# A two-layer graph kernel: rows are normalised first and scaled from the result, and one group's moments are computed earlier

## The chip, the core and the metric

The kernel runs on one core of a Trainium2 chip. The core has a matrix engine (TensorE, "PE" in the profile), two elementwise engines (VectorE, "DVE", and ScalarE, "ACT"), GpSimd ("POOL") and a queue engine (SyncE, "SP") that issues most DMA transfers. Each engine works through its own list of instructions in order. They meet only at semaphores: an instruction raises one when it is done, and another engine's instruction waits for a value. The metric is the device time of one execution in microseconds, median over several runs.

## The reference

The inputs are x (4096 x 128), a sparse matrix adj (4096 x 4096, stored dense), 4096 eigenvalues, a scalar t, a weight W (128 x 128) and a bias b. Cut to what is computed:

```python
# layer 0: spectral filter, adj is used as evecs
x_spec = einsum('nk,nc->kc', adj, x)
out = einsum('nk,kc->nc', adj, exp(-evals * max(t, 1e-8))[:, None] * x_spec)
x = layernorm(x + out)
# layer 1: normalised adjacency
d = rowsum(adj) ** -0.5            # 0 where the row sum is 0
h = (d[:, None] * adj * d[None, :]) @ x
x = layernorm(x + (h @ W.T + b))
```

So there are three products with the 64 MB matrix: adj^T x, adj (coefs x_spec), and adj (d x). The third needs d times the normalised rows; the rows themselves are needed again for the residual of layer 1.

## The kernel before

**Units.** Each pass streams adj in 64 units of 128 x 2048 numbers, 1 MB each; units 0 to 63 are pass 0, 64 to 127 pass 1, 128 to 191 pass 2. Per unit SyncE loads `raw`, ScalarE makes the high part (`high`, a rounded copy, line 284 for passes 1 and 2), VectorE the low part (`low` = raw - high, line 594), and TensorE does twelve matmuls of 512 columns: four of high with stat_low (line 467), four of high with stat_high (line 470), four of low with stat_high (line 476). There are 7 `raw`, 6 `high` and 5 `low` buffers: high part u waits until TensorE is done with unit u-6, low part u with u-5, and load u waits for low part u-7.

**Groups.** The 32 tiles of 128 rows form 8 groups of 4 tiles. In passes 1 and 2 unit s of a pass is group s // 8 and PSUM bank s % 8, up to the last two groups, whose units are interleaved from unit 180 on so that the banks end one after another; unit 180 is the first of group 7, and the first bank's end. TensorE can start a group only when stat_high and stat_low of its rows are there (`stat_ready`, raised by line 601).

**From pass 1 to pass 2.** For group g in pass 2 the chain is: VectorE adds the residual into `nodes` (`add_residual`), takes moments of the rows (`row_stats`: four bn_stats, four bn_aggr, var_eps, lines 649 to 654), GpSimd raises var_eps to -0.5 (`rstd`, line 571), VectorE makes `shift` = -mean x rstd (line 658), `d_rstd` = rstd x d (line 661) and `d_shift` = shift x d (line 663) and raises `scales_ready`; these three are the function `scales`. ScalarE then makes `scaled` = nodes x d_rstd + d_shift, one ACTIVATE for each of four tiles (`scale`, line 328), and from it stat_high (line 301); VectorE makes stat_low from both (line 601). Apart from this ScalarE normalises `nodes` in place with rstd and shift (`normalise`, line 338) and raises `normed`, upon which VectorE adds the bias (`add_bias`, line 669).

**The order.** Every engine's order is written out by hand in loops over units u, with tests such as u % 8 == 6 that say behind which unit's part a group's step stands. Where the text says "place 6" it means a unit with u % 8 == 6. For groups 3 to 6 ScalarE makes `scaled` behind the high part at place 6 and normalises behind that at place 7; VectorE takes moments behind the low part at place 1 and calls `scales` behind place 4, adds the previous group's bias behind place 5, and makes stat_low behind place 7. Group 2 has `scaled` at place 7. Group 7 has `scales` behind low part 179, `scaled` behind high part 181, the bias of group 6 and stat_low behind low part 181.

**The tail.** When a bank of pass 2 ends, ScalarE evacuates it, TensorE multiplies it with W ("weighing", line 526), VectorE multiplies by d and adds the residual (line 675) and takes moments, and ScalarE normalises; each such step of VectorE stands behind one more low part.

Of the kernel before, what the change touches and what calls it, by code (L numbers as in the profile page):

```python
# [5 lines left out]
def spectral_gcn_kernel(  # L6
# [92 lines left out]
    with ctx:  # L99
        def sb(name, shape, dt=fp32):  # L100
            return ctx.enter_context(nc.sbuf_tensor(name, shape, dt))
# [34 lines left out]
        d_rstd = sb("d_rstd", [P, GROUPS, GROUP])  # L136
        d_shift = sb("d_shift", [P, GROUPS, GROUP])
# [38 lines left out]
        scaled_ready = sem("scaled_ready")  # L176
# [87 lines left out]
        def _(act):  # L264
# [58 lines left out]
            def scale(g):  # L323
                act.wait_ge(scales_ready, g + 1)
                if g:
                    act.wait_ge(stat_ready, 2 * GROUPS + g)
                for m in range(GROUP):
                    last = act.activation(scaled[:, m, :], nodes[:, g * GROUP + m, :], ACT.Identity,  # L328
                                          bias=d_shift[:, g, m:m + 1], scale=d_rstd[:, g, m:m + 1])
                last.then_inc(scaled_ready, 1)  # L330
                act.wait_ge(scaled_ready, g + 1)
                stat_high_part(2 * GROUPS + g)

            def normalise(c, members=range(GROUP)):
                g = c % GROUPS
                for m in members:
                    rows = nodes[:, g * GROUP + m, :]
                    last = act.activation(rows, rows, ACT.Identity, bias=shift[:, c, m:m + 1],  # L338
                                          scale=rstd[:, c, m:m + 1])
                return last  # L340

# [27 lines left out]
            for k in range(BANKS):  # L369
                if k < TURNED:  # L370
                    evacuate(BANKS + k)
                if k == 3:
                    scale(0)
                if k == 5:
                    normalise(0).then_inc(normed, 1)
                split_high(PASS + LAST + HIGHS + k)
            for u in range(2 * PASS + HIGHS, ends[0] + HIGHS):
                split_high(u)
                g = (u - 2 * PASS) // BANKS + 1
                if g < GROUPS - 1 and u % BANKS == (7 if g == 2 else 6):  # L380
                    scale(g)
                if g < GROUPS - 1 and u % BANKS == 7:
                    normalise(g).then_inc(normed, 1)
                if u == 2 * PASS + LAST - 3:
                    scale(GROUPS - 1)
                if u == 2 * PASS + LAST - 2:
                    normalise(GROUPS - 1).then_inc(normed, 1)
# [192 lines left out]
        def _(dve):  # L580
# [44 lines left out]
            def read_spectrum(k):  # L625
# [4 lines left out]
                else:  # L630
                    dve.wait_ge(blocks_moved, 16 * MOVES)
                    dve.tensor_tensor(by_block(spectrum(k)), moved[:, :, k - TURNED],  # L632
# [23 lines left out]
            def scales(c):  # L656
# [3 lines left out]
                if c < GROUPS:  # L660
                    dve.tensor_tensor(d_rstd[:, c, :], rstd[:, c, :], d_inv[:, tiles_of(c)], ALU.mult)
                    step_done(last)
                    last = dve.tensor_tensor(d_shift[:, c, :], shift[:, c, :], d_inv[:, tiles_of(c)], ALU.mult)  # L663
# [108 lines left out]
            for k in range(BANKS):  # L772
# [9 lines left out]
                if k == 1:  # L782
                    scales(0)
                if k == 4:
                    stat_low_part(2 * GROUPS)
                if k == 6:
                    dve.wait_ge(bank_read, BANKS + 2)
                    row_stats(1).then_inc(var_ready, 1)
            dve.wait_ge(small_loaded, 16)
            for u in range(2 * PASS + LOWS, ends[0] + LOWS + 1):  # L790
# [15 lines left out]
                if u % BANKS == (5 if g < 3 else 4) and g < GROUPS - 1:  # L806
                    scales(g)
# [81 lines left out]
```

## Time and profile before

| | |
|---|---|
| runs | 553.08, 553.04, 552.28 us, median 553.04 |
| the profiled execution | 549.3 us, span 547.5 us from first to last instruction |
| mean granted TensorE clock | 0.998 of 2.4 GHz |
| TensorE busy | 535.6 us (98%), 2396 matmuls |
| VectorE busy | 508.7 us (93%), 550 instructions |
| ScalarE busy | 438.9 us (80%), 536 instructions |
| GpSimd busy | 50.7 us (9%) |
| DMA | 209.26 MB, mean 382 GB/s |
| normalising, line 338 | 62 ACTIVATEs, 481 ns each |
| scaled rows, line 328 | 32 ACTIVATEs, 483 ns each |

A busy share is an average over stages. It says which engine has little idle time in all, not which one is waited for in a given stretch; for that the timelines of the engines are laid side by side. In a timeline, equal instructions that follow each other are one row with a count, and a number in brackets is the time that the engine stood idle before the row, with the instruction that ended it. An instruction's duration is a little longer than the distance to its successor's start, since they overlap. DMA transfers are shown only through the instructions that wait for them.

### The profile page before, as it was taken

What the parts mean: (1) busy time and instruction counts of PE and PEld (TensorE: products, weight loads), DVE (VectorE), ACT (ScalarE), POOL (GpSimd) and SP (SyncE); (2) the same over time, 40 slices, a digit from 0 to 9 for tenths busy, and PEclk for the clock granted to TensorE, in tenths of its full rate; (3) what the DMA queues carried; (4) which work ended last, traced back from release to release, by engine and by line L of the source; (5) the groups of instructions that cost most, each with busy time, mean ns of one, the idle gap of its engine ahead of it and who ended that gap; (6) DMA issues with size and microseconds to landing.
All of it is one profiled execution on the core that took longest, in us unless ns stands there. A gap on an engine that the chain in (4) does not pass through costs nothing.

```text
span 547.5 us, 6668 instructions
## 1 busy us (share of the span) xinstructions
PE 535.6 (98%) x2396; PEld 442.7 (81%) x2396; DVE 508.7 (93%) x550; ACT 438.9 (80%) x536; POOL 50.7 (9%) x26
## 2 busy tenths in 40 slices
PE   6999999999999999999999999999999999999995
PEld 4788888888888888888888888888888888888884
DVE  5999988898899887999999998998999999999997
ACT  6999988778776856877777777959889798889664
POOL 0000000000000000220000000220220220220353
PEclk9999999999999999999999999999999999999999
DMA  8999999999999999999999999999999999999312
GB/s 335 417 421 419 418 420 419 418 420 422 418 420 421 402 249 418 420 422 421 422 420 422 421 422 421 421 365 294 420 419 422 417 414 393 384 388 411 157 61 94
DMA packets 32961, 209.26 MB, mean 382 GB/s; under 512 B 4000, under 2 KB 4896, under 8 KB 8736
## 3 DMA queue, kind: packets, MB, share of 16 engines
q1 hardware_dynamic: 32208, 207.59, 94.2%
q10 hardware_dynamic: 720, 1.25, 0.6%
q8 instruction: 19, 0.31, 0.2%
q14 instruction: 14, 0.11, 0.1%
HBM read 203.57 MB, written 2.10 MB: 376 GB/s over the span
## 4 chain that ended last, share of the span: by engine, by line
PE 92%; DVE 5%; DMA 1%; issue 1%; ACT 1%; POOL 0%; POOLq 0%; DVEq 0%; ACTq 0%
PE bank L476 20%; PE bank L467 20%; PE bank L470 20%; PE bank L425 11%; PE bank L434 10%; PE bank L430 10%; DVE low L594 2%; DVE nodes L675 1%; DVE stats L649 1%; DMA nodes<-in_x_dram 1%; DVE moments L652 0%; POOL rstd L571 0%; PE bank L526 0%; ACT high L284 0%; PE bank L449 0%
## 5 line engine op out<-in xcount | busy, mean ns | idle before, releaser
L594 DVE TENSOR_TENSOR low<-raw,high 128x2048 fp32r<-128x2048 f32 (+1 forms) x264 | 441.0, 1707 | 27.6 <-ACT high L280 14.1
L284 ACT ACTIVATE high<-raw 128x2048 fp32r<-128x2048 f32 x128 | 240.9, 1910 | 41.6 <-DMA raw<-in_adj_t_dram 32.9
L280 ACT ACTIVATE high<-raw 128x512 fp32r<-128x512 f32 (+1 forms) x136 | 136.2, 1003 | 23.6 <-DMA raw<-in_adj_dram 23.4
L476 PE MATMUL bank<-low,stat_high 128*128 128x512 f32 x508 | 136.9, 391 | 0.0
L467 PE MATMUL bank<-high,stat_low 128*128 128x512 f32 x508 | 135.9, 389 | 0.0
L470 PE MATMUL bank<-high,stat_high 128*128 128x512 f32 x508 | 135.8, 389 | 0.0
L467 PEld LDWEIGHTS bank<-high,stat_low 128*128 128x128 f32 x508 | 95.3, 188 | 20.0
L470 PEld LDWEIGHTS bank<-high,stat_high 128*128 128x128 f32 x508 | 95.3, 188 | 19.9
L476 PEld LDWEIGHTS bank<-low,stat_high 128*128 128x128 f32 x508 | 94.6, 188 | 19.5 <-DVE low L594 0.4
L425 PE MATMUL bank<-high,stat_high 128*128 128x512 f32 x248 | 79.0, 393 | 5.6 <-ACT high L280 5.6
L434 PE MATMUL bank<-low,stat_high 128*128 128x512 f32 x248 | 78.9, 393 | 0.0
L430 PE MATMUL bank<-high,stat_low 128*128 128x512 f32 x248 | 78.8, 392 | 0.0
L571 POOL TENSOR_TENSOR rstd<-var_eps,minus_half 128x4 f32<-128x4 f32 x15 | 40.9, 2725 | 263.6 <-DVE var_eps L654 263.6
L425 PEld LDWEIGHTS bank<-high,stat_high 128*128 128x128 f32 x248 | 47.0, 190 | 15.7 <-issue 5.3
L434 PEld LDWEIGHTS bank<-low,stat_high 128*128 128x128 f32 x248 | 46.9, 189 | 11.1 <-DVE low L594 1.2
L430 PEld LDWEIGHTS bank<-high,stat_low 128*128 128x128 f32 x248 | 47.0, 189 | 9.6
L338 ACT ACTIVATE nodes<-nodes,shift,rstd 128x128 f32<-128x128 f32 x62 | 25.5, 481 | 5.4 <-DVE shift L658 4.5
L568 POOL TENSOR_TENSOR row_pow<-row_safe,minus_half 128x32 f32<-128x32 f32 x1 | 7.4, 7422 | 227.5 <-DVE row_safe L766 227.5
L328 ACT ACTIVATE scaled<-nodes,d_shift,d_rstd 128x128 f32<-128x128 f32 x32 | 13.2, 483 | 16.1 <-DVE d_shift L663 16.1
L280 ACT ACTIVATION_READ_ACCUMULATOR high<-raw 128x1 f32 x136 | 25.2, 185 | 0.0
L313 ACT ACTIVATE evac<-bank 128x512 f32<-128x512 f32 x11 | 6.5, 594 | 9.4 <-PE bank L476 6.9
L301 ACT ACTIVATE stat_high<-scaled 128x512 fp32r<-128x512 f32 x15 | 9.5, 634 | 5.2 <-DVE scaled L632 3.5
(68 smaller groups left out, 135.8 us busy)
## 6 DMA issues: line engine op xcount, KB each, us to landing
raw<-in_adj_t_dram SPq DMA_DIRECT2D x128, 1024.0 KB, 11.7
raw<-in_adj_dram SPq DMA_DIRECT2D x61, 1024.0 KB, 14.1
moved<-blocks SPq DMA_DIRECT2D x32, 96.0 KB, 5.4
nodes<-in_x_dram SPq DMA_DIRECT2D x7, 256.0 KB, 14.4
out_dram<-nodes SPq DMA_DIRECT2D x7, 256.0 KB, 2.0
raw<-in_adj_dram SPq DMA_DIRECT2D x3, 512.0 KB, 8.1
raw<-in_adj_dram SPq DMA_DIRECT2D x2, 256.0 KB, 3.7
raw<-in_adj_dram ACTq DMA_DIRECT2D x2, 256.0 KB, 5.4
```

The costliest lines, as they stand in the source:

```text
L280: act.activation(high[u % HIGHS][:, cols], raw[u % RAWS][:, cols], ACT.Copy, accum_out=row_parts[:, tile:tile + 1, h * HALF_BANKS + p])\
L284: act.activation(high[u % HIGHS][:, cols], raw[u % RAWS][:, cols], ACT.Copy)\
L328: last = act.activation(scaled[:, m, :], nodes[:, g * GROUP + m, :], ACT.Identity, bias=d_shift[:, g, m:m + 1], scale=d_rstd[:, g, m:m + 1])
L338: last = act.activation(rows, rows, ACT.Identity, bias=shift[:, c, m:m + 1], scale=rstd[:, c, m:m + 1])
L425: pe.matmul(psum[h * HALF_BANKS + q][:, :], s_high, a_high[:, cols], start=(tile == 0), stop=False)
L430: pe.matmul(psum[h * HALF_BANKS + q][:, :], s_low, a_high[:, cols], start=False, stop=False)
L434: mm = pe.matmul(psum[h * HALF_BANKS + q][:, :], s_high, a_low[:, cols], start=False, stop=False)
L467: pe.matmul(psum[k][:, :], s_low[:, m, :], a_high[:, cols], start=(g == 0 and m == 0), stop=False)
L470: pe.matmul(psum[k][:, :], s_high[:, m, :], a_high[:, cols], start=False, stop=False)
L476: mm = pe.matmul(psum[k][:, :], s_high[:, m, :], a_low[:, cols], start=False, stop=(g == GROUPS - 1 and m == GROUP - 1))
L571: pool.tensor_tensor(rstd[:, c, :], var_eps[:, c, :], minus_half[:, 0:GROUP], ALU.pow)\
L594: dve.tensor_tensor(low[u % LOWS][:, cols], raw[u % RAWS][:, cols], high[u % HIGHS][:, cols].bitcast(fp32), ALU.subtract).then_inc(low_rea ...
```

## The change

`d_rstd` and `d_shift` are gone, and with them two small VectorE instructions and one wait in each of eight groups. ScalarE normalises a group's rows first, now in a function `next_rows`, and then makes `scaled` from the normalised rows with `d_inv` alone: a Copy with one per-partition scale in place of an Identity with a per-partition scale and bias. In groups 3 to 6 `next_rows` stands behind the high part at place 5 and `scale` behind that at place 6; in group 7 they stand behind high parts 180 and 181; in group 2 both behind place 7; in group 0 both ahead of high part 129; in group 1 ahead of and behind high part 134. VectorE's moments of group 1 move from k = 6 to k = 3 of the loop over low parts 125 to 132, its `scales` from behind low part 133 to k = 6. The coefficient product of pass 1 also waits for the previous group's stat_low.

```diff
-            def scale(g):
-                act.wait_ge(scales_ready, g + 1)
-                if g:
-                    act.wait_ge(stat_ready, 2 * GROUPS + g)
-                for m in range(GROUP):
-                    last = act.activation(scaled[:, m, :], nodes[:, g * GROUP + m, :], ACT.Identity,
-                                          bias=d_shift[:, g, m:m + 1], scale=d_rstd[:, g, m:m + 1])
-                last.then_inc(scaled_ready, 1)
-                act.wait_ge(scaled_ready, g + 1)
-                stat_high_part(2 * GROUPS + g)
...
+            def next_rows(g):
+                act.wait_ge(scales_ready, g + 1)
+                normalise(g).then_inc(rows_ready, 1)
+                act.wait_ge(rows_ready, g + 1)
+
+            def scale(g):
+                if g:
+                    act.wait_ge(stat_ready, 2 * GROUPS + g)
+                for m in range(GROUP):
+                    tile = g * GROUP + m
+                    last = act.activation(scaled[:, m, :], nodes[:, tile, :], ACT.Copy, scale=d_inv[:, tile:tile + 1])
+                last.then_inc(normed, 1)
+                act.wait_ge(normed, g + 1)
+                stat_high_part(2 * GROUPS + g)
...
                 if k == 3:
+                    next_rows(0)
                     scale(0)
-                if k == 5:
-                    normalise(0).then_inc(normed, 1)
                 split_high(PASS + LAST + HIGHS + k)
+            next_rows(1)
             for u in range(2 * PASS + HIGHS, ends[0] + HIGHS):
                 split_high(u)
                 g = (u - 2 * PASS) // BANKS + 1
+                if g < GROUPS - 1 and u % BANKS == (7 if g == 2 else 5):
+                    next_rows(g)
                 if g < GROUPS - 1 and u % BANKS == (7 if g == 2 else 6):
                     scale(g)
-                if g < GROUPS - 1 and u % BANKS == 7:
-                    normalise(g).then_inc(normed, 1)
+                if u == 2 * PASS + LAST - 4:
+                    next_rows(GROUPS - 1)
                 if u == 2 * PASS + LAST - 3:
                     scale(GROUPS - 1)
-                if u == 2 * PASS + LAST - 2:
-                    normalise(GROUPS - 1).then_inc(normed, 1)
...
                     dve.wait_ge(blocks_moved, 16 * MOVES)
+                    dve.wait_ge(stat_ready, GROUPS + k)
...
-                if c < GROUPS:
-                    dve.tensor_tensor(d_rstd[:, c, :], rstd[:, c, :], d_inv[:, tiles_of(c)], ALU.mult)
-                    step_done(last)
-                    last = dve.tensor_tensor(d_shift[:, c, :], shift[:, c, :], d_inv[:, tiles_of(c)], ALU.mult)
                 last.then_inc(scales_ready, 1)
...
                 if k == 1:
                     scales(0)
+                if k == 3:
+                    dve.wait_ge(bank_read, BANKS + 2)
+                    row_stats(1).then_inc(var_ready, 1)
                 if k == 4:
                     stat_low_part(2 * GROUPS)
                 if k == 6:
-                    dve.wait_ge(bank_read, BANKS + 2)
-                    row_stats(1).then_inc(var_ready, 1)
+                    scales(1)
...
-                if u % BANKS == (5 if g < 3 else 4) and g < GROUPS - 1:
+                if u % BANKS == (5 if g == 2 else 4) and 1 < g < GROUPS - 1:
                     scales(g)
```

The first place is ScalarE's list around the scales of group 3. Before (the high parts are those of units 149, 150, 151; the last number in raw_loaded is the buffer, unit modulo 7):

```order
L284 ACTIVATE high<-raw 128x2048 [waits products_done,raw_loaded2_0]
L284 ACTIVATE high<-raw 128x2048 [waits products_done,raw_loaded3_0]
L328 ACTIVATE scaled<-nodes,d_shift,d_rstd 128x128 [waits stat_ready,scales_ready]
L328 ACTIVATE scaled<-nodes,d_shift,d_rstd 128x128 x3
L301 ACTIVATE stat_high<-scaled 128x512 [waits products_done,scaled_ready]
L284 ACTIVATE high<-raw 128x2048 [waits products_done,raw_loaded4_0]
L338 ACTIVATE nodes<-nodes,shift,rstd 128x128 x4
```

ScalarE's list at the same place in the changed kernel:

```order
L282 ACTIVATE high<-raw 128x2048 [waits products_done,raw_loaded2_0]
L325 ACTIVATE nodes<-nodes,shift,rstd 128x128 [waits scales_ready]
L325 ACTIVATE nodes<-nodes,shift,rstd 128x128 x3
L282 ACTIVATE high<-raw 128x2048 [waits products_done,raw_loaded3_0,rows_ready]
L339 ACTIVATE scaled<-nodes,d_inv 128x128 [waits stat_ready]
L339 ACTIVATE scaled<-nodes,d_inv 128x128 x3
L299 ACTIVATE stat_high<-scaled 128x512 [waits products_done,normed]
L282 ACTIVATE high<-raw 128x2048 [waits products_done,raw_loaded4_0]
```

The high part of unit 150 (raw_loaded3) stood ahead of the instruction that waits for scales_ready; it now stands behind it, and the four normalising instructions stand ahead of both the scaled rows and the high part of unit 151 (raw_loaded4). The same holds for groups 4 to 7.

The second place is VectorE's list from pass 1 to pass 2, from the low part of unit 129 before, and of unit 128 in the changed kernel. Before, with group 1's moments (BN_STATS, BN_AGGR) behind the low part of unit 131:

```order
L594 TENSOR_TENSOR low<-raw,high 128x2048 [waits products_done,high_ready]
L619 STREAM_TRANSPOSE blocks<-bank 128x4x128 [waits products_done]
L601 TENSOR_TENSOR stat_low<-scaled,stat_high 128x512 [waits stat_high_ready]
L594 TENSOR_TENSOR low<-raw,high 128x2048 [waits products_done,high_ready]
L619 STREAM_TRANSPOSE blocks<-bank 128x4x128 [waits products_done]
L594 TENSOR_TENSOR low<-raw,high 128x2048 [waits products_done,high_ready]
L619 STREAM_TRANSPOSE blocks<-bank 128x4x128 [waits products_done]
L649 BN_STATS stats<-nodes 128x6 [waits bank_read]
L649 BN_STATS stats<-nodes 128x6 x3
L652 BN_AGGR moments<-stats 128x2 [waits norm_step]
L652 BN_AGGR moments<-stats 128x2 x3
L654 TENSOR_SCALAR var_eps<-moments 128x4 [waits norm_step]
```

VectorE's list at the same place in the changed kernel:

```order
L596 TENSOR_TENSOR low<-raw,high 128x2048 [waits products_done,high_ready]
L621 STREAM_TRANSPOSE blocks<-bank 128x4x128 [waits products_done]
L652 BN_STATS stats<-nodes 128x6 [waits bank_read]
L652 BN_STATS stats<-nodes 128x6 x3
L655 BN_AGGR moments<-stats 128x2 [waits norm_step]
L655 BN_AGGR moments<-stats 128x2 x3
L657 TENSOR_SCALAR var_eps<-moments 128x4 [waits norm_step]
L596 TENSOR_TENSOR low<-raw,high 128x2048 [waits products_done,high_ready]
L621 STREAM_TRANSPOSE blocks<-bank 128x4x128 [waits products_done]
L603 TENSOR_TENSOR stat_low<-scaled,stat_high 128x512 [waits stat_high_ready]
L596 TENSOR_TENSOR low<-raw,high 128x2048 [waits products_done,high_ready]
L621 STREAM_TRANSPOSE blocks<-bank 128x4x128 [waits products_done]
```

The moments of group 1 have moved ahead of group 0's stat_low, past three low parts, three transposes and the stat_low itself.

## Rows read from the trace of the kernel before

**Rows 1.** Stretches; columns: us, busy us of each engine (instructions), PEclk, DMA share, GB/s.

```profile
395.00:500.00 105.00, 105.00 (x464) 86.92 (x464) 103.94 (x116) 91.40 (x86) 14.95 (x5) 1.00 1.00 405
508.00:537.00 29.00, 29.00 (x153) 24.73 (x152) 28.38 (x89) 18.92 (x29) 14.94 (x5) 1.00 0.22 89
```

**Rows 2.** Timeline of TensorE; columns: start us, duration us, engine, line, operation, count.

```profile
424.07 1.07 PE L467 MATMUL bank<-high,stat_low 128*128 128x512 f32 x4
...
500.23 1.07 PE L467 MATMUL bank<-high,stat_low 128*128 128x512 f32 x4
```

**Rows 3.** Timeline of VectorE, group 3 to group 4, as rows 2.

```profile
410.72 0.15 DVE L658 SCALAR_TENSOR_TENSOR shift<-moments,rstd 128x4 f32<-128x4 f32 x1
...
410.98 2.29 DVE L594 TENSOR_TENSOR low<-raw,high 128x2048 fp32r<-128x2048 f32 x1
...
413.79 4.48 DVE L594 TENSOR_TENSOR low<-raw,high 128x2048 fp32r<-128x2048 f32 x2
418.20 0.68 DVE L601 TENSOR_TENSOR stat_low<-scaled,stat_high 128x512 fp32r<-128x512 f32 x1
...
423.81 0.86 DVE L649 BATCH_NORM_STATS2 stats<-nodes 128x6 f32<-128x128 f32 x4
...
425.19 6.70 DVE L594 TENSOR_TENSOR low<-raw,high 128x2048 fp32r<-128x2048 f32 x3
431.81 0.15 DVE L658 SCALAR_TENSOR_TENSOR shift<-moments,rstd 128x4 f32<-128x4 f32 x1
```

**Rows 4.** Waits of ScalarE, 349 to 500 us: total us, times, longest.

```profile
ACT scaled L328 <- DVE d_shift L663: 16.1, 7, 4.6
```

**Rows 5.** Timeline of ScalarE, group 3; in brackets the idle time before.

```profile
411.10 1.66 ACT L328 ACTIVATE scaled<-nodes,d_shift,d_rstd 128x128 f32<-128x128 f32 x4 [1.95 <-DVE d_shift L663]
...
413.33 1.91 ACT L284 ACTIVATE high<-raw 128x2048 fp32r<-128x2048 f32 x1
```

**Rows 6.** Timeline, weighing on TensorE and first addition on VectorE in the tail.

```profile
504.90 1.16 PE L526 MATMUL bank<-small_sb,evac 128*128 128x128 f32 x8
...
510.52 1.12 DVE L675 SCALAR_TENSOR_TENSOR nodes<-bank,d_inv,nodes 128x128 f32<-128x128 f32 x4
```

**Rows 7.** Timeline of VectorE, group 0's stat_low.

```profile
355.33 0.65 DVE L601 TENSOR_TENSOR stat_low<-scaled,stat_high 128x512 fp32r<-128x512 f32 x1
```

**Rows 8.** Groups of ScalarE's instructions by shape: busy us, mean ns, idle before.

```profile
L328 ACT ACTIVATE scaled<-nodes,d_shift,d_rstd 128x128 f32<-128x128 f32 x32 | 13.2, 483 | 16.1 <-DVE d_shift L663 16.1
...
L289 ACT ACTIVATE stat_high<-nodes 128x128 fp32r<-128x128 f32 x4 | 1.2, 297 | 0.4 <-DMA nodes<-in_x_dram 0.4
```

**Rows 9.** Timeline of ScalarE and VectorE, group 2.

```profile
391.39 1.65 ACT L328 ACTIVATE scaled<-nodes,d_shift,d_rstd 128x128 f32<-128x128 f32 x4 [0.54 <-DVE d_shift L663]
...
395.16 3.71 ACT L284 ACTIVATE high<-raw 128x2048 fp32r<-128x2048 f32 x2
...
397.09 2.29 DVE L594 TENSOR_TENSOR low<-raw,high 128x2048 fp32r<-128x2048 f32 x1 [0.72 <-ACT high L284]
```

**Rows 10.** Timeline of VectorE, the last group.

```profile
479.29 2.28 DVE L594 TENSOR_TENSOR low<-raw,high 128x2048 fp32r<-128x2048 f32 x1
...
492.91 0.15 DVE L658 SCALAR_TENSOR_TENSOR shift<-moments,rstd 128x4 f32<-128x4 f32 x1
...
498.79 2.28 DVE L594 TENSOR_TENSOR low<-raw,high 128x2048 fp32r<-128x2048 f32 x1
```

**Rows 11.** Stretches at the start and the end, columns as rows 1.

```profile
5.35:9.10 3.75, 3.75 (x9) 2.89 (x10) 2.03 (x4) 2.24 (x7) 0.00 (x0) 1.00 1.03 405
543.50:547.50 4.00, 0.00 (x0) 0.00 (x0) 1.24 (x7) 0.88 (x2) 0.73 (x1) 0.69 0.37 131
```

**Rows 12.** Timeline, end of TensorE's last half and VectorE's use.

```profile
539.86 0.64 PE L499 MATMUL bank<-low,stat_high 128*128 128x256 f32 x4
...
541.41 0.49 DVE L696 TENSOR_TENSOR evac<-bank,evac 128x128 f32<-128x128 f32 x2
```

More of the change, by code:

```diff
@@ L135, in spectral_gcn_kernel @@
         shift = sb("shift", [P, NORMS, GROUP])
-        d_rstd = sb("d_rstd", [P, GROUPS, GROUP])
-        d_shift = sb("d_shift", [P, GROUPS, GROUP])
         psum = [ctx.enter_context(nc.psum_tensor(f"bank{k}", [P, BANK], fp32)) for k in range(BANKS)]
@@ L175, in spectral_gcn_kernel @@
         scales_ready = sem("scales_ready")
-        scaled_ready = sem("scaled_ready")
+        rows_ready = sem("rows_ready")
         normed = sem("normed")
```

## The prediction

> **What bounds the kernel now.** I read the busy shares, then stretches, then the waits, then the timelines of the three engines side by side. The stretches first: between 395 and 500 us TensorE is busy 105.00 of 105.00 us and VectorE 103.94 [rows 1]. The reader should see two engines without a gap, and the question is which one has a margin. TensorE's blocks of four matmuls give it: the first of unit 152 starts at 424.07 and that of unit 180 at 500.23 [rows 2], so 28 units take 76.16 us, 2.72 us each, 21.76 us for the eight units of a group. VectorE's shift of group 3 starts at 410.72 and the next one at 431.81 [rows 3]: 21.09 us per group. VectorE gains 0.7 us a group on TensorE and is ahead, so TensorE sets the pace, and it waits for nobody. ScalarE is the idle one: it waited 16.1 us in seven pieces for d_shift before it could make the scaled rows [rows 4]. For group 3 it had finished the high part of unit 150 at 409.15 and sat 1.95 us until 411.10 [rows 5]. That idle time costs nothing now, because high parts are made far ahead of their use.
>
> At the end it is otherwise. From 508 to 537 us TensorE and VectorE are busy 29.00 and 28.38 of 29 us [rows 1], and the chain that ends last runs over VectorE's low parts, additions and moments. A shift of VectorE's first tail instruction therefore shifts the end by as much. TensorE's results lie ready there: the weighing of bank 0 ends at 506.06 and its addition starts on VectorE at 510.52 [rows 6], 4.5 us of slack.
>
> **The change part by part.** *The two small instructions.* On VectorE d_rstd, a wait for its own step and d_shift go. Three small instructions and the wait take 0.26 us now (410.72 to 410.98) [rows 3]; the one that is left I take at a quarter of it, 0.07. That is 0.19 us saved in each of eight groups.
>
> *Group 1's moments.* They move from k = 6 to k = 3, ahead of the low part for unit 129, and in front of group 0's stat_low. Group 0's stat_low ran 355.33 to 355.98 [rows 7], and TensorE begins unit 128 at 424.07 - 24 x 2.72 = 358.8. The moments take 1.38 us (423.81 to 425.19 is the same row for another group [rows 3]), less 0.19: stat_low would end near 357.2, 1.6 us before it is needed. No stall. What is gained: ScalarE no longer sits 4.6 us before group 1 [rows 4], but group 2 is gated by loads again and most of it is given back, except for the 0.8 us below.
>
> *The wait on stat_ready ahead of the coefficient product* is for VectorE's own earlier instruction in the same queue: nothing.
>
> *The order on ScalarE.* This is the term that decides. Before, the queue around a group's scales is: high part 6 (unit 150, 158, ... at place 6 of its group), **wait for the scales**, scaled rows, stat_high, high part 7, normalising. Now it is: high part 5, **wait for the scales**, normalising, high part 6, scaled rows, stat_high, high part 7. High part 6 used to be finished while ScalarE had nothing else to do. It now stands behind the wait, and so does the whole normalising ahead of high part 7. Queued behind the wait are thus both high parts, VectorE's low parts 6 and 7 wait for them, and TensorE for those.
>
> Let N be the moment at which ScalarE starts to normalise a group, just after VectorE's shift. Then: normalising 1.65 + 0.04; high part 6, 1.92 until it is read by another engine and 1.83 until ScalarE goes on; so the scaled rows start at N + 3.52. Four rows with two per-partition operands take 1.66 [rows 5]. The new ones are a Copy with one such operand, which the trace lacks. A 128x128 ACTIVATE with none takes 297 ns, with two 483 ns [rows 8], so the bounds are 0 to 0.74 us saved per four, and I take the middle, one operand of two: 390 ns each, 0.37 us saved. The Trainium skill (ScalarE: Activation LUTs, What ACT_TABLE_LOAD costs) says that each per-partition pointer adds about 93 ns to 186 + 0.833 N ns; by that rule the row would be 386 ns, and this trace agrees at both ends (293 and 479 against 297 and 483).
> Then stat_high and high part 7: from the scaled rows' start to high part 7's start is 2.23 now (411.10 to 413.33) [rows 5], 1.86 with the cheaper rows. High part 7 starts at N + 3.52 + 1.86 = N + 5.38, ends at N + 7.30, and low part 7 starts at **N + 7.33**. VectorE meanwhile has low part 5, the bias and low part 6 to do. That is 0.26 - 0.19 + 2.81 + 2.20, about 5.0 us (410.98 to 413.79, then 2.20) [rows 3]. It stands still 2.3 us in each group.
>
> From low part 7's start to the next N: stat_low starts 2.20 later, and from 418.20 to the next shift at 431.81 is 13.61 [rows 3], and 0.19 for shift and its signal: 16.00. The loop per group is 7.33 + 16.00 = **23.33 us** against TensorE's 21.76. The gap is 1.57 us a group, first out of VectorE's lead, then out of the end.
>
> *Where the loop starts.* For group 2 the high part before the wait (unit 143) keeps its place. It ended at 390.85 and the scaled rows waited 0.54 more [rows 9]. Without that wait, and with normalising now ahead of high part 144 just as it was before, the three steps take 3.54 instead of 3.77: high part 144 starts at 394.31 instead of 395.16. VectorE waited for just that part (0.72 us idle before 397.09) [rows 9], so it starts 0.8 us sooner. N for group 3 is 411.10 - 0.83 - 0.19 = 410.08. Groups 4, 5 and 6: 433.41, 456.74, 480.07.
>
> *When TensorE notices.* The low part of a group's third unit, behind the moments, ends at N + 18.8. TensorE's low block of unit n starts at 424.07 + 2.72 (n - 152) + 1.82, the last term being two of its three blocks. In group 5 (unit 170) the part is there at 475.5 and wanted at 474.85: late by 0.7. In group 6 unit 177's part, which ends at N + 16.6 = 496.7, is wanted at 493.89: late by 2.8.
>
> *The last group.* Low part 175 starts at 480.07 + 7.33 = 487.40. From 479.29 to the shift at 492.91 is 13.62 [rows 10], + 0.19: N = 501.21. High part 181 ends at N + 3.61, low part 181 starts at N + 3.64 and takes 2.20, bias 0.60, stat_low 0.68: done at 508.3. TensorE wanted it at 500.23 [rows 2]: unit 180 is 8.2 us late, with 5.3 us of it in one piece. Low part 182, which opens VectorE's unbroken tail, starts at N + 7.33 = 508.54; before it started at 498.79 [rows 10]. **+9.75 us.** Its tail holds the same instructions as before, so the end moves by 9.75.
>
> *TensorE's clock after the 5.3 us.* Its first matmuls run at the low level, 1.2 GHz: from 5.35 to 9.1 us it starts nine, 0.42 us apart, against 0.23 later (105.00 us for 464) [rows 1, 11] (the pace tells it; the clock column has no record there and reads 1.00). After its last matmul, in the final 4 us, the mean granted clock is 0.69 [rows 11]: it falls when TensorE is idle. I expect a fall in the long wait, and nine matmuls at 0.19 more are 1.7 us. TensorE would be 8.2 + 1.7 = 9.9 late and VectorE 9.75, and the 4.5 us of slack above covers it.
>
> The profiled execution took 549.3 us with a span of 547.5; it becomes 559.1. The runs shown have a median of 553.04, 3.7 above the profiled one, so the forecast is 553.04 + 9.75 = **562.8 us**. With the bounds of the scaled row the same sum gives +7.6 (297 ns) and +12.0 (483 ns): 560.6 and 565.0.
>
> **The rivals.**
> (a) *ScalarE's idle time swallows it; no change, 553.* For it: 16.1 us of idle time against 0 us of extra work. Against it: the idle time lies ahead of the wait and the moved work behind it. It would hold only if VectorE reached low part 7 later than N + 7.3, and the rows say N + 5.0.
> (b) *TensorE's end rules.* The low level may last twice as long as at the start, or come after the shorter waits too. The matmuls then lose 4 to 5 us, not 1.7, and TensorE is 12.5 to 13 late. Before, its last half ends at 540.50 and VectorE takes it up at 541.41 [rows 12]; that 0.9 us of slack would be used up, and the time is 553.04 + 12.5 - 0.9 or a little more, 565 to 566. For it: two or three waits of 1 to 2 us ahead of the long one. Against it: they are short, and the matmuls between them dense. The Trainium skill (TensorE: Matmul & The Clock Gate, Part 1: The HAM clock gate) tells of a half-rate clock when the engine has been idle; of that this trace shows the start and the end of the kernel alone.
> (c) *Faster.* If high part 6 did not in effect stand behind the wait (the scales came ready before ScalarE had finished it, thanks to group 1's early moments), VectorE would keep its 0.8 and save 0.19 in each of five groups. Low part 182 would start 1.8 us sooner. TensorE would then end the kernel, and its slack at the very end is 0.9 [rows 12]: 552.1. It decides from the point at which N comes before ScalarE is through with high part 5, so that nothing stands still. At group 3 ScalarE, even with high part 6 in addition, was through at 409.15, and N is 410.1: it misses by more than 0.9 us.
>
> **How the numbers follow.** The loop through ScalarE, with its three prices for the row, 0.81; (b) 0.10; (a) 0.06; (c) 0.03. The range is from the cheapest row less a microsecond for overlaps that I booked too dearly to (b)'s end: 559.5 to 566.2. It leaves out (a) and (c) and a little on each side. About 0.2%, 1.1 us, is what a measurement of this kernel can tell from no change. Slower 0.91, within 0.2% 0.06, faster 0.03.
>
> **What would show it.** On ScalarE, before the normalising of groups 3 to 7, idle times that *grow* beyond 2 us, since ScalarE finishes high part 5 and nothing else is allowed. On VectorE, idle times ended by ScalarE's high part, once or twice in each of groups 3 to 7, some 2 us together, where now there is one of 0.7 in all. The distance between two shifts near 23.3. TensorE busy less than all of 395 to 500, with its first wait around 475, and one wait of about 5 us before unit 180, with a lower granted clock after it. The new Copy near 390 ns. The forecast falls if the shifts stay 21 us apart, or if high part 7 is ready before VectorE wants it.

## The result

The changed kernel takes 559.37 us (median of six, 558.96 to 565.08) against 551.67 for the kernel before (median of six, 549.41 to 553.08; the three runs shown ahead were the first half of them). The measured ratio of these runs is 1.0186, 95% interval 1.0151 to 1.0222: slower, by an amount that may lie on either side of 2%. It isn't the quotient of the two medians, which is 1.0140; the six runs of before spread over 3.7 us and those of the changed kernel over 6.1. The forecast was 562.8 us, or a ratio of 562.8 / 553.04 = 1.0176, with a range of 559.5 to 566.2 us. So the ratio came out as forecast, and the median lies 0.1 us below the range. The profiled execution took 558.96 us with a span of 557.1, 9.6 above the 547.5 of before.

In the changed kernel the line numbers have moved a little: high parts of passes 1 and 2 are line 282, normalising 325, scaled rows 339, low parts 596, stat_low 603, shift 661; the first block of a unit's matmuls is line 469, the block that reads the low part 478.

The stretches of the changed kernel, with the columns of rows 1:

```profile
395.00:500.00 105.00, 103.41 (x449) 83.20 (x448) 95.08 (x100) 80.75 (x73) 14.94 (x5) 1.00 0.96 375
503.50:508.28 4.78, 0.00 (x0) 0.00 (x0) 3.50 (x3) 4.75 (x8) 0.00 (x0) 0.68 0.98 362
508.28:512.10 3.82, 3.82 (x9) 3.05 (x10) 3.74 (x2) 3.82 (x4) 0.00 (x0) 0.50 0.96 354
518.00:547.00 29.00, 29.00 (x154) 24.78 (x153) 28.38 (x90) 19.05 (x30) 14.94 (x5) 1.00 0.18 71
```

The first row answers to the one of 395 to 500 us in [rows 1]. TensorE has lost its unbroken 105.00, and VectorE works 95.08 us of it instead of 103.94. That is the first thing to see: no engine is full in this stretch any more, which points to a chain through several engines. The last row is the tail, 10 us later than the 508 to 537 of [rows 1] and just as full (29.00 and 28.38 there): what was lost was lost ahead of it.

ScalarE's timeline around the scales of group 3, which answers to [rows 5]:

```profile
404.28 1.92 ACT L282 ACTIVATE high<-raw 128x2048 fp32r<-128x2048 f32 x1 [0.55 <-DMA raw<-in_adj_t_dram]
410.13 1.66 ACT L325 ACTIVATE nodes<-nodes,shift,rstd 128x128 f32<-128x128 f32 x4 [3.93 <-DVE shift L661]
411.82 1.92 ACT L282 ACTIVATE high<-raw 128x2048 fp32r<-128x2048 f32 x1
413.64 1.26 ACT L339 ACTIVATE scaled<-nodes,d_inv 128x128 f32<-128x128 f32 x4
...
415.47 12.72 ACT L282 ACTIVATE high<-raw 128x2048 fp32r<-128x2048 f32 x7
```

High part 149 ends at 406.20. Then ScalarE stands for 3.93 us, normalises at 410.13, and makes high part 150 only at 411.82. Before, that part lay ahead of the wait, done at 409.15. The wait has grown from 1.95 to 3.93, since the part that used to fill it has gone behind it. VectorE's timeline of the same time, which answers to [rows 3]:

```profile
409.95 0.15 DVE L661 SCALAR_TENSOR_TENSOR shift<-moments,rstd 128x4 f32<-128x4 f32 x1
...
412.22 0.68 DVE L668 TENSOR_TENSOR nodes<-nodes,small_sb 128x512 f32<-128x512 f32 x1
413.77 2.29 DVE L596 TENSOR_TENSOR low<-raw,high 128x2048 fp32r<-128x2048 f32 x1 [0.87 <-ACT high L282]
417.41 2.29 DVE L596 TENSOR_TENSOR low<-raw,high 128x2048 fp32r<-128x2048 f32 x1 [1.34 <-ACT high L282]
...
433.24 0.15 DVE L661 SCALAR_TENSOR_TENSOR shift<-moments,rstd 128x4 f32<-128x4 f32 x1
```

The two brackets are what matters. VectorE is through with the bias at 412.9 and waits 0.87 for high part 150, then 1.34 for high part 151. From shift to shift it is 23.29 us, against 21.09 in [rows 3]. It repeats in the groups after. All of VectorE's waits for ScalarE's high parts from 395 to 520 us (total, times, longest):

```profile
DVE low L596 <- ACT high L282: 11.0, 10, 1.5
```

One of the ten is the 0.72 of group 2 that was there before, eight are the pairs of groups 3 to 6, and the last is 1.46 in group 7.

TensorE's timeline at its first wait of more than half a microsecond, and around unit 180, which answers to the second of [rows 2] and the first of [rows 6]:

```profile
475.55 1.20 PE L478 MATMUL bank<-low,stat_high 128*128 128x512 f32 x4 [0.58 <-DVE low L596]
...
508.28 2.07 PE L469 MATMUL bank<-high,stat_low 128*128 128x512 f32 x4 [5.00 <-DVE stat_low L603]
...
514.73 1.05 PE L528 MATMUL bank<-small_sb,evac 128*128 128x128 f32 x8
```

It waits 0.58 us before the low block at 475.55; its four waits for low parts come to 1.5 us in all. Unit 180 begins at 508.28 where it began at 500.23, after 5.00 us for stat_low. VectorE in the last group and at the start of the tail, which answers to [rows 10] and the second of [rows 6]:

```profile
500.92 0.15 DVE L661 SCALAR_TENSOR_TENSOR shift<-moments,rstd 128x4 f32<-128x4 f32 x1
...
504.73 2.29 DVE L596 TENSOR_TENSOR low<-raw,high 128x2048 fp32r<-128x2048 f32 x1 [1.46 <-ACT high L282]
...
507.54 0.68 DVE L603 TENSOR_TENSOR stat_low<-scaled,stat_high 128x512 fp32r<-128x512 f32 x1
508.36 8.90 DVE L596 TENSOR_TENSOR low<-raw,high 128x2048 fp32r<-128x2048 f32 x4
...
520.11 0.34 DVE L674 SCALAR_TENSOR_TENSOR nodes<-bank,d_inv,nodes 128x128 f32<-128x128 f32 x1
```

Low part 182 starts at 508.36 instead of 498.79, 9.57 later, and the first addition at 520.11 instead of 510.52, 9.59 later. The span is 9.6 longer. The weighing that it needs was done at 515.78, so TensorE has 4.3 us of slack there.

One thing comes ahead of any comparison of such starts. The profiled executions don't enter pass 2 at the same time, whatever the change does. Group 0's shift stands where pass 1 ends. Before:

```profile
346.61 0.16 DVE L658 SCALAR_TENSOR_TENSOR shift<-moments,rstd 128x4 f32<-128x4 f32 x1 [0.30 <-POOL rstd L571]
```

In the changed kernel:

```profile
345.81 0.16 DVE L661 SCALAR_TENSOR_TENSOR shift<-moments,rstd 128x4 f32<-128x4 f32 x1 [0.31 <-POOL rstd L573]
```

The profiled execution of the changed kernel is 0.8 us ahead there. Counted from group 0's shift, low part 182 starts 162.55 us later instead of 152.18, and the change costs 10.4 us, not 9.6. Of the ten profiled executions of this study the earliest comes to this shift at 345.50 and the latest at 348.72.

### The profile page after: what moved, and what is told of

It is laid out like the page before. It is cut to its first block, busy times and chain, and to the rows that moved or that the text cites. A ratio compares the mean times of both kernels' runs of the same rounds, so it can differ in the third digit from the quotient of the medians.

```text
span 557.1 us, 6652 instructions
## 1 busy us (share of the span) xinstructions
PE 538.8 (97%) x2396; PEld 444.2 (80%) x2396; DVE 508.1 (91%) x534; ACT 436.5 (78%) x536; POOL 50.7 (9%) x26
## 4 chain that ended last, share of the span: by engine, by line
PE 84%; DVE 9%; issue 3%; ACT 2%; DMA 1%; POOL 0%; POOLq 0%; ACTq 0%; DVEq 0%
PE bank L478 18%; PE bank L469 17%; PE bank L472 17%; PE bank L427 10%; PE bank L432 10%; PE bank L436 10%; DVE low L596 5%; DVE stats L652 1%; DVE nodes L674 1%; ACT high L282 1%; DMA nodes<-in_x_dram 1%; DVE moments L655 1%; POOL rstd L573 0%; PE bank L451 0%; PE bank L448 0%
## 5 line engine op out<-in xcount | busy, mean ns | idle before, releaser
L652 DVE BATCH_NORM_STATS2 stats<-nodes 128x6 f32<-128x128 f32 x60 | 13.0, 279 | 0.1
```

The lines of the kernel that those rows point to most:

```text
L652: last = dve.bn_stats(stats[:, c, m, :], nodes[:, g * GROUP + m, :])
```

## The experiments

All ratios are against the kernel before, from runs on the same chip in alternation; they differ by up to 0.0024 from the quotient of the two medians. The theory is the prediction's: what stands behind the wait for the scales on ScalarE (N is when it ends) decides when VectorE gets high part 7, and with that the length of a loop that goes round once per group. Rival A says that normalising ahead of the scaled rows is what costs; rival B that group 1's early moments do; rival C, made after the result, that the 5 us wait ahead of unit 180 is of group 7's own making.

**Only the place moved back.**

```diff
-                if g < GROUPS - 1 and u % BANKS == (7 if g == 2 else 5):
+                if 1 < g < GROUPS - 1 and u % BANKS == (7 if g == 2 else 6):
                     next_rows(g)
...
-                if u == 2 * PASS + LAST - 4:
+                if u == 2 * PASS + LAST - 3:
                     next_rows(GROUPS - 1)
```

> The changed kernel with next_rows moved back behind the high part at place 6 (group 7: behind high part 181), so that the wait for the scales stands behind that high part again; normalising first, the cheaper Copy and group 1's early moments stay. Theory of the order on ScalarE: high part 7 then starts at N + 3.5 and low part 7 at N + 5.5, the loop is 5.5 + 16.0 = 21.5 us, below TensorE's 21.76, so TensorE has no wait between 395 and 500 us, low part 182 starts near 499.3 instead of 508.4, and the time is that of the kernel before, ratio 1.000, within 0.2% (+0.5 us by the sum). Rival A, that the normalising ahead of the scaled rows is what costs: most of the loss stays, some 5 us or more, ratio 1.009 or more. Rival B, that group 1's early moments cost: nothing is regained, ratio 1.017.

Measured: 550.48 us against 550.29, ratio 1.0001 (0.9973 to 1.0029). The loss is gone, to within the 0.3% of the interval, with normalising still first and with the cheaper Copy, group 1's early moments and the added wait on stat_ready all in place. So none of these makes the loss by itself, and rivals A and B fall at once. The stretch of 395 to 500 us:

```profile
395.00:500.00 105.00, 105.00 (x465) 86.98 (x464) 101.75 (x105) 89.43 (x86) 14.94 (x5) 1.00 0.99 400
```

VectorE from one shift to the next:

```profile
410.60 0.15 DVE L661 SCALAR_TENSOR_TENSOR shift<-moments,rstd 128x4 f32<-128x4 f32 x1
...
416.26 2.29 DVE L596 TENSOR_TENSOR low<-raw,high 128x2048 fp32r<-128x2048 f32 x1 [0.51 <-ACT high L282]
...
432.09 0.15 DVE L661 SCALAR_TENSOR_TENSOR shift<-moments,rstd 128x4 f32<-128x4 f32 x1
```

The loop is 21.49 us (expected 21.5), 0.4 longer than before, with a wait of 0.51; TensorE needs 21.76 and is busy 105.00 of 105.00 again.

**Group 1's early moments alone**, on the kernel before.

```diff
+                if k == 3:
+                    dve.wait_ge(bank_read, BANKS + 2)
+                    row_stats(1).then_inc(var_ready, 1)
...
                 if k == 6:
-                    dve.wait_ge(bank_read, BANKS + 2)
-                    row_stats(1).then_inc(var_ready, 1)
+                    scales(1)
```

> The kernel before with group 1's moments and scales earlier on VectorE as in the changed kernel, and nothing else. Theory: group 0's stat_low ends 1.4 us later, 1.4 us before TensorE wants it, and group 2 starts 0.5 us sooner at most: ratio 0.999 to 1.000, no change that can be measured. Rival B: it costs what the change costs, ratio near 1.017.

Measured: 549.42 us, ratio 0.9985 (0.9964 to 1.0005): no change that can be told, and nothing of a loss. Group 0's stat_low, 355.33 in [rows 7], now stands here:

```profile
355.62 0.65 DVE L601 TENSOR_TENSOR stat_low<-scaled,stat_high 128x512 fp32r<-128x512 f32 x1
```

It is later by 0.3 us on this run's clock, whose pass 1 ran 1.1 us ahead of that of [rows 7]; so by 1.4 in its own terms, and TensorE does not wait for it.

**One high part behind the wait, nothing else.** In the kernel before, the old scaled rows go up behind the high part at place 5, group 7's behind 180; the normalising stays behind high part 7.

```diff
-                if g < GROUPS - 1 and u % BANKS == (7 if g == 2 else 6):
+                if g < GROUPS - 1 and u % BANKS == (7 if g == 2 else 6 if g == 1 else 5):
                     scale(g)
...
-                if u == 2 * PASS + LAST - 3:
+                if u == 2 * PASS + LAST - 4:
                     scale(GROUPS - 1)
```

> The kernel before with the old scale (d_rstd, d_shift, scaled rows first, normalising behind high part 7) moved up behind the high part at place 5 in groups 3 to 6 and behind 180 in group 7, so that high part 6 alone moves behind the wait. Theory: low part 6 ends at N + 6.4 and low part 7 starts there against N + 4.9, the loop is 22.6 us against 21.76; N of group 7 is 499.2 instead of 493.3, low part 182 starts at 506.8 instead of 498.8, +8.0 us, ratio 1.0145. Rival A: without the normalising on the chain the time is that of before, ratio 1.000 to 1.003.

Measured: 558.11 us, ratio 1.0132 (1.0101 to 1.0163). This is the other half of the answer to rival A: without any normalising ahead of the scaled rows, and with the old instructions, the place alone costs seven tenths of what the change costs (1.32% of 1.86%). The rest comes with the other parts of the change, the normalising ahead among them, which cost nothing in the first experiment, where the loop stayed below TensorE's 21.76. VectorE's timeline from shift to shift:

```profile
434.41 0.15 DVE L658 SCALAR_TENSOR_TENSOR shift<-moments,rstd 128x4 f32<-128x4 f32 x1
...
438.95 4.50 DVE L594 TENSOR_TENSOR low<-raw,high 128x2048 fp32r<-128x2048 f32 x2 [1.38 <-ACT high L284]
...
457.12 0.15 DVE L658 SCALAR_TENSOR_TENSOR shift<-moments,rstd 128x4 f32<-128x4 f32 x1
```

TensorE's wait for stat_low (total, times, longest):

```profile
PE bank L467 <- DVE stat_low L601: 5.7, 1, 5.7
```

The loop is 22.71 us (22.6 expected) with one wait of 1.38 before low part 6; in the changed kernel, with normalising ahead as well, it is 23.29.

**The dose.** The changed kernel with one more high part behind the wait.

```diff
-                if g < GROUPS - 1 and u % BANKS == (7 if g == 2 else 5):
+                if g < GROUPS - 1 and u % BANKS == (7 if g == 2 else 4):
                     next_rows(g)
```

> The changed kernel with next_rows behind the high part at place 4 instead of 5 in groups 3 to 6, so that one more high part (place 5) stands behind the wait: the dose. Theory: 1.81 more per loop, 25.1 us from shift to shift, low part 7 at N + 9.1; N of group 7 is 508.4, low part 182 starts at 515.7, +16.9 us against before, ratio 1.0305. Rival A and B: as the changed kernel, ratio 1.0185.

Measured: 565.79 us (564.64 to 568.48), ratio 1.0258 (1.0225 to 1.0292). VectorE from one shift to the next:

```profile
436.75 0.15 DVE L661 SCALAR_TENSOR_TENSOR shift<-moments,rstd 128x4 f32<-128x4 f32 x1
...
440.56 2.29 DVE L596 TENSOR_TENSOR low<-raw,high 128x2048 fp32r<-128x2048 f32 x1 [3.67 <-ACT high L282]
...
446.01 2.29 DVE L596 TENSOR_TENSOR low<-raw,high 128x2048 fp32r<-128x2048 f32 x1 [0.35 <-ACT high L282]
...
461.83 0.16 DVE L661 SCALAR_TENSOR_TENSOR shift<-moments,rstd 128x4 f32<-128x4 f32 x1
```

The loop is 25.08 us, as expected, one high part (1.8) above the changed kernel's 23.29. By the medians the total is 15.5 us above before, by the ratio about 14.2, not 16.9, and the expected ratio of 1.0305 lies outside the interval. The trace shows no such shortfall. Three rows of it, all on VectorE: group 0's shift, the addition of group 2's moved blocks, and low part 144 behind its wait:

```profile
347.52 0.16 DVE L661 SCALAR_TENSOR_TENSOR shift<-moments,rstd 128x4 f32<-128x4 f32 x1 [0.30 <-POOL rstd L573]
...
383.53 0.69 DVE L646 TENSOR_TENSOR nodes<-moved,nodes 128x512 f32<-128x512 f32 x1 [2.56 <-DMA moved<-blocks]
...
398.04 2.29 DVE L596 TENSOR_TENSOR low<-raw,high 128x2048 fp32r<-128x2048 f32 x1 [0.73 <-ACT high L282]
```

Counted from group 0's shift, low part 182 (517.27) is 17.6 us later than before. That is what was expected: 16.9 on the clock of the changed kernel's trace, which is 0.8 ahead. The profiled execution, at 568.48, is the slowest of the six, and of the other five no trace is kept; why their median is lower than the loops would have it stays open.

**Which groups.** Groups 3 to 6 moved back to place 6 with group 7 left behind 180 (the first of the two edits of the first experiment), and the reverse (the second of them).

> The changed kernel with next_rows behind the high part at place 6 in groups 3 to 6 only; group 7 keeps it behind high part 180. Theory (the loop of groups 3 to 6 makes the delay, and group 7's own order adds its last piece): the loop is 21.5 us, N of group 7 comes near 493.8, low part 182 starts at N + 7.3 = 501.1 against 498.8, unit 180 is 0.7 us late: +2.3 us, ratio 1.004. Rival C, that the 5 us wait before unit 180 is of group 7's own making: nearly all of the loss stays, ratio 1.014 or more.

> The changed kernel with next_rows of group 7 alone moved behind high part 181; groups 3 to 6 keep place 5. Theory: N of group 7 stays near 501.1, low part 182 starts at N + 5.5 = 506.6 instead of 508.4: +7.8 us against before, ratio 1.014. Rival C: the wait before unit 180 goes and with it nearly all of the loss, ratio 1.003 or less.

Measured: 553.81 us, ratio 1.0063 (1.0042 to 1.0084), and 557.99 us, ratio 1.0137 (1.0115 to 1.0158). In the first, VectorE's timeline from group 7's shift to the tail:

```profile
495.91 0.15 DVE L661 SCALAR_TENSOR_TENSOR shift<-moments,rstd 128x4 f32<-128x4 f32 x1
...
499.73 2.29 DVE L596 TENSOR_TENSOR low<-raw,high 128x2048 fp32r<-128x2048 f32 x1 [1.47 <-ACT high L282]
...
503.36 2.29 DVE L596 TENSOR_TENSOR low<-raw,high 128x2048 fp32r<-128x2048 f32 x1
```

And TensorE's wait for stat_low:

```profile
PE bank L469 <- DVE stat_low L603: 2.2, 1, 2.2
```

Low part 182 starts 7.45 after the shift, as in the changed kernel (500.92 to 508.36), but the shift is 5.0 us sooner. The ratio is 0.2% above the 1.004 expected. TensorE waits 2.2 us and not 0.7: in this run the shift of group 3 comes at 412.14, 2.2 us later than in the changed kernel's trace, and the loops behind it carry that on to group 7. Of the 2.2, 1.5 were there at group 0's shift already (347.31 against 345.81), and 0.7 came from a longer wait for the moved blocks (3.23 against 2.55). Both lie ahead of the place that was edited. In the second, VectorE's shift of group 7:

```profile
501.67 0.15 DVE L661 SCALAR_TENSOR_TENSOR shift<-moments,rstd 128x4 f32<-128x4 f32 x1
```

TensorE's wait for stat_low in it:

```profile
PE bank L469 <- DVE stat_low L603: 3.4, 1, 3.4
```

And its stretch of the tail:

```profile
508.00:537.00 29.00, 29.00 (x141) 24.39 (x141) 28.55 (x65) 22.60 (x25) 9.64 (x4) 0.94 0.47 195
```

Group 7's shift is as late as in the changed kernel (501.67 against 500.92), and the time is 1.4% above before. Rival C falls: the long wait before unit 180 is the sum of the loops before it (without their loss, 1.0063 is left of 1.0186), and group 7's own order adds the smaller part.

**The wait ends sooner, ScalarE's order untouched.**

```diff
-                if u % BANKS == (5 if g == 2 else 4) and 1 < g < GROUPS - 1:
+                if u % BANKS == (5 if g == 2 else 3) and 1 < g < GROUPS - 1:
                     scales(g)
-                if u == 2 * PASS + LAST - BANKS + 3:
+                if u == 2 * PASS + LAST - BANKS + 2:
                     scales(GROUPS - 1)
```

> The changed kernel, ScalarE's order untouched, with VectorE's scales one low part sooner (behind the low part at place 3 in groups 3 to 6, behind 178 in group 7), so that N comes 2.2 us sooner in each group. Theory: VectorE reaches low part 7 at N + 7.1 and waits 0.2 us there instead of 2.2 in two pieces; the loop is 21.1 us, below TensorE's 21.76; low part 182 starts near 497.9 against 498.8 before; TensorE rules and has 0.9 us of slack at the end: ratio 0.998 to 1.000. Rival A (work on ScalarE's chain costs whatever releases it): 2.2 us once regained and not per group, ratio 1.013.

Measured: 549.33 us, ratio 0.9995 (0.9973 to 1.0016). The stretch of 395 to 500 us:

```profile
395.00:500.00 105.00, 105.00 (x465) 86.95 (x464) 103.43 (x106) 91.72 (x88) 14.94 (x5) 1.00 1.01 410
```

VectorE's shifts of groups 4 and 5:

```profile
430.51 0.15 DVE L661 SCALAR_TENSOR_TENSOR shift<-moments,rstd 128x4 f32<-128x4 f32 x1
...
451.60 0.15 DVE L661 SCALAR_TENSOR_TENSOR shift<-moments,rstd 128x4 f32<-128x4 f32 x1
```

This is the cure from the other side. ScalarE executes the very list of the changed kernel, with both high parts and the normalising behind the wait, and nothing is lost, since VectorE asks for high part 7 one low part later after N. The loop is 21.09 us, and from 405 to 520 us VectorE never waits for a high part. So the work behind the wait costs nothing by itself; it costs where it is longer than what VectorE has left to do.

**Both moves**, a candidate for faster.

> Both moves: next_rows behind the high part at place 6 (181 in group 7) and VectorE's scales at place 3 (178), a candidate for faster than both kernels. Theory: VectorE never waits for ScalarE from group 3 on, the loop is its own work, 20.9 us; low part 182 starts near 497; the end comes sooner only by TensorE's 0.9 us of slack: ratio 0.998, 0.997 to 1.000.

Measured: 549.23 us, ratio 0.9995 (0.9976 to 1.0013). It is not faster than before in a way that can be told. VectorE's timeline, two shifts and one low part in the tail:

```profile
448.99 0.15 DVE L661 SCALAR_TENSOR_TENSOR shift<-moments,rstd 128x4 f32<-128x4 f32 x1
...
469.89 0.15 DVE L661 SCALAR_TENSOR_TENSOR shift<-moments,rstd 128x4 f32<-128x4 f32 x1
...
506.30 2.29 DVE L596 TENSOR_TENSOR low<-raw,high 128x2048 fp32r<-128x2048 f32 x1 [0.24 <-PE bank L478]
```

The loop is 20.90 us, VectorE's own work, and VectorE now waits for TensorE (0.24 before a low part at 506.30). From 395 to 500 us TensorE was full before the change and is full here, so a shorter loop of the other two has nothing to bring in that stretch; whether another order would bring something elsewhere was not tried. None of the kernels here beats the one before beyond its interval.

## Why the prediction came out

*What bounds it, and ScalarE's place behind the wait.* This was the term that decided. On the common clock the starts came out to about a tenth: N was forecast at 410.08, 433.41, 456.74, 480.07 and 501.21, and the trace has ScalarE's normalising at 410.13, 433.42, 456.71, 480.01 and 501.10. Low part 182 was forecast 9.75 later and is 9.57 later. The loop was put at 23.33 and is 23.29, and VectorE's standstill at 2.3 a group and is 2.21. That the loss hangs on the order is shown by three experiments: the place moved back, one high part alone behind the wait, and the earlier release. But the agreement of the starts, other than that of the loop, is in part luck; see group 1's moments below.

*The scaled row.* The trace of before had no such form. The middle between its two neighbours was 390 ns. The row of the changed kernel (busy us, mean ns, idle before):

```profile
L339 ACT ACTIVATE scaled<-nodes,d_inv 128x128 f32<-128x128 f32 x32 | 10.1, 387 | 0.1
```

It takes 387 ns. The Trainium skill (ScalarE: Activation LUTs, What ACT_TABLE_LOAD costs) gives 186 ns + 0.833 ns per element of a row, and about 93 ns more for each per-partition pointer. By that rule this row is estimated at 386 ns, and the trace agrees. The change does save about 0.4 us a group on ScalarE (four rows took 1.66, now 1.26) and 0.19 on VectorE. Both are in the forecast's sum, and both are small against the 1.8 of one high part.

*Group 1's moments, and where the loop starts.* Forecast: no stall, and a gain given back to the loads except for 0.8 us. That there is no stall the second experiment bears out. What gives the gain back shows as VectorE's wait for the moved blocks of group 2 (2.55 us, ended by the DMA):

```profile
381.82 0.69 DVE L646 TENSOR_TENSOR nodes<-moved,nodes 128x512 f32<-128x512 f32 x1 [2.55 <-DMA moved<-blocks]
...
396.32 2.29 DVE L596 TENSOR_TENSOR low<-raw,high 128x2048 fp32r<-128x2048 f32 x1 [0.72 <-ACT high L282]
```

VectorE starts low part 144 at 396.32 instead of 397.09 [rows 9], 0.77 sooner where 0.83 was forecast. This agreement is luck. Counted from group 0's shift the start comes 50.51 us later, and it was 50.48 before: nothing is gained, and the 0.77 is the head start of this one execution. The wait for the blocks doesn't swallow a head start either: the run with `next_rows` at place 4 has the same instructions up to there, entered 1.71 us later, waited 2.56 for the blocks and comes to low part 144 after 50.52. N of group 3 was forecast 1.02 sooner (0.83 and 0.19) and is 0.97 sooner, of which 0.80 is the head start and 0.17 the change. Over the seven profiled executions with these instructions the 50.5 varies from 49.3 to 51.2, as the wait for the blocks does from 1.2 to 3.2, and with the early moments alone it was 50.0, so there may be some gain on average; the changed kernel's trace doesn't show it. This is the term of the sum that was mis-sized: 0.83 forecast, nothing in the trace. Without it the forecast would have been 10.6 against the 10.4 that the trace shows from group 0's shift.

*TensorE's waits.* Forecast 0.7 us late at 474.85 and 2.8 late at 493.89; the blocks start at 475.55 and 496.64, 0.7 and 2.75 late. The forecast did not have what came before: TensorE had the same head start of 0.8 us and lost most of it in small waits, since it starts unit 160 at 445.03 and unit 169 at 470.18, against 445.83 and 470.31 before. So on its own clock it was 1.5 and 3.6 late, and again the close match is the head start's. Unit 180: forecast 8.2 us late, with a wait of 5.3; it is 8.05 late and waited 5.00.

*The clock.* The granted clock averages 0.68 from 503.50 to 508.28, while TensorE does nothing, and 0.50, the 1.2 GHz level, from 508.28 to 512.10, over the first nine matmuls of unit 180. They cost some 1.8 us more, 1.7 was forecast. The weighing of bank 0 is 514.73 instead of 504.90, 9.83 later, 9.9 forecast. The slack, 4.5 us before and 4.3 here, covered it, and rival (b) did not come about in this kernel: the low level was as long as at the start, not twice as long. With `next_rows` at place 4 it did last longer, as the last section shows.

*The rivals (a) and (c).* Rival (a) needed VectorE to come to low part 7 after it was ready; VectorE came there first and waited (0.87 and 1.34). Rival (c) needed the scales before ScalarE was through with its high parts; ScalarE waited 3.93 us for them, in the row at 410.13.

*The absolute time* is where the forecast was off: 562.8 against 559.37, 3.4 us too much, and 559.37 is just below the range, which begins at 559.5. The step that missed is the base, a median of three runs: 553.04, where six runs have 551.67; that is 1.4 of it. The other 2.0 is the difference between +9.75 and the +7.7 of the two medians. The sum as a whole is not what missed by 2.0: the ratio of 1.0186 is 10.2 us of 550, the profiled spans differ by 9.6, and the profiled execution was forecast at 559.1 and took 558.96. What is left is scatter between runs, and where in the kernel it arises stays open, apart from what the traces show ahead of group 0's shift and in the wait for the moved blocks.

## What to carry to other kernels

Idle time of an engine ahead of a wait is not idle time that moved work can use: what counts is which side of the wait the work stands on. Where two engines hand work to each other once per group, write down how long after the release the second one asks, and how long the first one needs behind the release; the larger of both, plus the rest of the round, is the loop, and it has to stay below the pace of the engine that bounds the kernel. A loop 1.5 us too long first drains a lead in silence and then costs in full (here the loops grew from 410 us on, and TensorE's first waits came behind 465), so compare the loop with the bound, not the time of the first group; and there are two cures, less behind the wait or an earlier release. And before starts of two traces are compared, find a point ahead of the change and count from there: a head start of one execution can look like a gain.

## What the runs showed that I had not expected

TensorE's clock did not fall in every wait. In the experiment with groups 3 to 6 moved back, TensorE waited 2.2 us for stat_low, and its mean granted clock was 1.00 from 495 to 508 and from 508 to 537 us. In the one with group 7 alone it waited 3.4 us, and the mean of 508 to 537 is 0.94. After the 5.00 us of the changed kernel it ran its first nine matmuls at 0.50, the 1.2 GHz level.

The length of the wait doesn't tell the length of the low level. With `next_rows` at place 4 TensorE waited 4.95 us, and ran low from unit 180's start:

```profile
517.19:521.10 3.91, 3.91 (x9) 3.13 (x10) 3.83 (x2) 3.91 (x4) 0.00 (x0) 0.50 0.81 327
```

It went on into the fourth block of four: the four blocks took from 517.19 to 523.84, 6.7 us where four took 3.6 before. The weighing of bank 0 came 7.6 us after unit 180's start instead of 4.7, so 2.9 us were lost, not 1.8. At that weighing TensorE was 19.9 us later than before and VectorE's tail 18.6, a difference of 1.3, and the slack at the end is 0.9 [rows 12]. VectorE waits there for TensorE's last but one weighing, a wait that neither the kernel before nor the changed one has:

```profile
559.34 0.61 DVE L712 SCALAR_TENSOR_TENSOR nodes<-bank,d_inv,nodes 128x128 f32<-128x128 f32 x2 [0.66 <-PE bank L506]
```

The span is 19.2 us longer, not 18.6; the difference is this wait. So a longer low level, which rival (b) had in mind, does reach the kernel's time in that run. In the other runs shown here the slack covered the fall.
